# Turning edge sums during the mask pass, and keeping 16-bit masks for a later pass, in a graph-network kernel

## The diff under test

**Edge sums.** The eight chunks of the first pass use banks 3 and 4, and 0 and 1, in turn, so TensorE no longer waits for ScalarE at a chunk's end. A new `edge_columns(q)` makes the seven column values of a chunk directly: `sums` is the stationary side and `sel` the moving one, four matmuls of seven columns. It runs at the third group of the next chunk, and for the last chunk behind it. Slope, difference and scaling then run once over all tiles in column form, and two transposes of 128 x 96 give `edge_rows` for the stores. ScalarE's copy sums each chunk's count of negatives through `accum_out`, and VectorE reduces eight numbers instead of 4096.

**Masks.** In the pass over the maxima both 16-bit masks are stored to DRAM (`mask_d`, 64 x 512 KB) by GpSimd, in tile order, between its other duties. Each maker of a mask waits, before it writes its one buffer again, until its earlier stores have landed. The even mask is `is_le` instead of `is_equal`. The last maximum pass loads these 64 masks instead of the 64 float pieces, into the ring's slots; ScalarE has no part in it. VectorE puts the diagonal back into the block of 32 of the 64 masks, and the fused operation's output has two buffers, with a wait for the one before last.

```diff
-        not_positive = [at(R + 82 + 4 * i, HALF, dt=BF16) for i in range(2)]
-        masked_src = at(R + 90, HALF)
+        not_positive = [at(8 * slot, HALF, dt=BF16) for slot in range(G)]
+        masked_src = [at(R + 82, HALF), at(R + 90, HALF)]
...
+        mask_d = nc.dram_tensor("mask_d", (STEPS, P, HALF), BF16, kind="Internal").ap()
...
-                                load(p, i + 4 * half, g, natural[...])
+                    for n in range(STEPS):
+                        sp.wait_ge(freed[n % G], n // G + used[p] + 1)
+                        sp.dma_start(not_positive[n % G], mask_d[n]).then_inc(loaded[n % G], 16)
...
+                    for g in range(G):
+                        if g == q:
+                            pool.wait_ge(loaded[4 + q % 4], ...)
+                            pool.tensor_tensor(d, d, not_i..., ALU.mult)
+                        n = G * q + g
+                        if g % 2:
+                            pool.wait_ge(S["no_edge_ready"], n // 2 + 1)
+                            pool.dma_start(mask_d[n], not_positive_edge).then_inc(S["odd_mask_stored"], 16)
+                        else:
+                            pool.wait_ge(S["even_mask_ready"], n // 2 + 1)
+                            pool.dma_start(mask_d[n], no_edge).then_inc(S["even_mask_stored"], 16)
+                        if g == 2 and q:
+                            pool.wait_ge(S["support_copied"], q + 1)
+                            pool.dma_start(sup_d[:, q * CH:(q + 1) * CH], sup_c)...
...
+            def edge_columns(q):
+                pe.wait_ge(S["sums_copied"], 2 * q + 2)
+                for t in range(B * q, B * q + B):
+                    last = pe.matmul(banks[6][:, 8 * t:8 * t + 7], sums[:, t * P:(t + 1) * P], sel[:, 0:7], start=True, stop=True)
+                last.then_inc(S["edge_cols_summed"], 1)
...
+                    if g == 2 and q:
+                        edge_columns(q - 1)
+            edge_columns(Q - 1)
+            for part in range(2):
+                pe.wait_ge(S["edge_values_scaled"], part + 1)
+                last = pe.transpose(banks[7][0:HEADS * T, part * P:(part + 1) * P], nmf[:, part, :], ident[:])
...
+                                settle(dve, "dve_settled")
+                                with dve.If(i) if part == 0 and g == 0 else nullcontext():
+                                    dve.wait_ge(S["even_mask_stored"], i * 64 + (128 * part + 8 * g))
+                                    settle(dve, "dve_settled")
+                                settle(dve, "dve_settled")
+                                link(v.tensor_scalar(no_edge, half_rows, 0.0, None, ALU.is_le))
+                                v.sem_inc(S["even_mask_ready"], 1)
...
+            ch(v.tensor_copy(ecol[:, :, 0:7], linear))
+            ch(v.scalar_tensor_tensor(ecol[:, :, 0:7], ecol[:, :, 0:7], SLOPE, linear, ALU.mult, ALU.max))
...
-                        dve.wait_ge(S["signs_ready"], i * G + (4 * G * half + g + 1))
-                        settle(dve, "dve_settled")
-                        ch(v.tensor_tensor_reduce(masked_src, not_positive[g % 2], ...))
-                        v.sem_inc(S["signs_used"], 1)
+                    dve.wait_ge(loaded[g], 16 * (used[PASS_GATMAX] + B * half + t // G + 1))
+                    if t // (T // 2) == half:
+                        ch(v.scalar_tensor_tensor(d, ident[:], sc(3)[:, t:t + 1], d, ALU.mult, ALU.add))
+                    if n >= 2:
+                        dve.wait_ge(freed[(n - 2) % G], used[PASS_GATMAX] + (n - 2) // G + 2)
+                    v.tensor_tensor_reduce(masked_src[t % 2], not_positive[g], ...).then_inc(freed[g], 1)
```

More of the change, by code:

```diff
@@ L299, in _ @@
                 elif p == PASS_GATMAX:
[L301 to L306, removed]
+                    sp.wait_ge(S["even_mask_stored"], 16 * (STEPS // 2))
+                    sp.wait_ge(S["odd_mask_stored"], 16 * (STEPS // 2))
+                    for n in range(STEPS):
+                        sp.wait_ge(freed[n % G], n // G + used[p] + 1)
+                        sp.dma_start(not_positive[n % G], mask_d[n]).then_inc(loaded[n % G], 16)
                     for n in range(STEPS):
@@ L503, in _ @@
             pe.wait_ge(S["const_loaded"], 16 * N_LOADS)
-            with pe.Fori(0, Q) as q:
+            def edge_columns(q):
[3 more added lines that the diff above has]
+                last.then_inc(S["edge_cols_summed"], 1)
+            for q in range(Q):
+                plus, minus = banks[(3, 0)[q % 2]], banks[(4, 1)[q % 2]]
                 for g in range(G):
@@ L840, in _ @@
                                 act.wait_ge(S["blocks_cleared"], i * G + (2 * G * (part // 3) + g + 2))
+                            settle(act, "act_settled")
+                            with act.If(i) if part == 0 and g == 0 else nullcontext():
+                                act.wait_ge(S["odd_mask_stored"], i * 64 + (128 * part + 8 * g))
+                                settle(act, "act_settled")
                             settle(act, "act_settled")
@@ L1007, in _ @@
             act.activation(rows[0:T, :], banks[2][0:T, 0:P], ACT.Copy).then_inc(S["gat_rows_ready"], 1)
-            for _ in range(2):
-                act.sem_inc(S["signs_used"], 1)
-            for half in range(2):
-                with act.Fori(0, 4) as i:
-                    for g in range(G):
-                        act.wait_ge(loaded[g], i * 16 + 16 * (used[PASS_GATMAX] + 4 * half + 1))
-                        act.wait_ge(S["signs_used"], i * G + (4 * G * half + g + 1))
-                        settle(act, "act_settled")
-                        act.activation(not_positive[g % 2], ring[g], ACT.Relu, bias=ones[:], scale=-STEEP)\
-                            .then_inc(S["signs_ready"], 1)
-                        act.wait_ge(S["signs_ready"], i * G + (4 * G * half + g + 1))
-                        act.sem_inc(freed[g], 1)
             act.wait_ge(S["gat_cols_turned"], 3)
@@ L1253, in _ @@
+            edge_values = nmf[:].rearrange("p a (h t) -> p a t h", h=HEADS)
+            v.tensor_scalar(edge_values[:, 0], ecol[:, :, 0:HEADS], -NEAR_UNIT, None, ALU.mult).then_inc(S["edge_values_scaled"], 1)
+            tt(ecol[:, :, 4:7], ecol[:, :, 4:7], ecol[:, :, 0:HEADS], ALU.subtract)
+            v.tensor_scalar(edge_values[:, 1], ecol[:, :, 4:7], -NEAR_UNIT, None, ALU.mult).then_inc(S["edge_values_scaled"], 1)
             at_count = slice(NEG0, NEG0 + 1)
-            ch(v.tensor_reduce(flag[at_count, :], sums[at_count, :], AX.X, ALU.max))
+            dve.wait_ge(S["sums_copied"], 2 * Q)
@@ L1255, in _ @@
+            ch(v.tensor_reduce(flag[at_count, :], negatives[at_count, :], AX.X, ALU.max))
             ts(flag[at_count, :], flag[at_count, :], 1.0, None, ALU.min)
```

130 lines of the change are left out of this document (48 added, 82 removed).

## The program it belongs to

```python
# first layer, each of three heads; N = 4096, H = 128
hW = h @ W
hp = (node_adj > 0).astype(hW.dtype) @ hW
hm = (node_adj < 0).astype(hW.dtype) @ hW
e_plus  = leaky_relu(concatenate([hp, hm], axis=1) @ a, 0.2)[:, 0]
e_minus = leaky_relu(concatenate([hm, hp], axis=1) @ a, 0.2)[:, 0]
att = where(edge_adj > 0, e_plus[None, :], NEG_INF)   # diagonal of edge_adj is zero
att = where(edge_adj < 0, e_minus[None, :], att)
att = softmax(att, axis=1)
head = att * edge_adj @ hW
# third layer
scores = a_src[None, :] + a_dst[:, None]
mask = (adj > 0)                                      # diagonal of adj is kept
s = where(scores > 0, scores, 0.2 * scores) * mask
s = s - max(s, axis=1)
e = exp(s) * mask
out = elu((e / (sum(e, axis=1) + 1e-8)) @ h)
```

## The kernel as it stood

| | us |
|---|---|
| median of three runs | 2973.37 |
| the profiled execution | 2981.2 |
| its span, first to last instruction | 2979.5 |
| TensorE busy / share of the span | 2198.4 / 74% |
| VectorE busy / share | 2044.6 / 69% |
| ScalarE busy / share | 1635.5 / 55% |
| GpSimd busy / share | 63.1 / 2% |
| DMA | 638.31 MB, mean 214 GB/s |
| mean granted TensorE clock | 0.868 |

### One profiled run, no edit

How to read it: one execution, slowest core, us unless ns; L and a number is a source line. 1 busy time by engine, 2 the same in 40 slices (tenths; PEclk the granted TensorE clock), 3 DMA queues, 4 the chain that set the end, 5 groups by cost and what they waited for, 6 DMA issues and landing times.

```text
span 2979.5 us, 20773 instructions
## 1 busy us (share of the span) xinstructions
PE 2198.4 (74%) x5969; PEld 942.8 (32%) x5969; DVE 2044.6 (69%) x2432; ACT 1635.5 (55%) x1518; POOL 63.1 (2%) x88
## 2 busy tenths in 40 slices
PE   4565355444689999999987499900079995999998
PEld 3112122111334444444433244400023332444443
DVE  7986999999769888888956645568889995100000
ACT  0004888988767777777736534357678884100000
POOL 1000000000000000000000000000000000000000
PEclk9757677777799999999998699955589997999999
DMA  7995577776533323332130188859966662989894
GB/s 249 387 389 211 213 277 283 265 267 250 208 115 108 102 99 127 105 107 99 57 141 0 34 288 271 282 212 383 362 227 228 212 230 95 307 297 307 298 311 166
DMA packets 167552, 638.31 MB, mean 214 GB/s; under 512 B 10778, under 2 KB 15178, under 8 KB 115882
## 3 DMA queue, kind: packets, MB, share of 16 engines
q1 hardware_dynamic: 161408, 606.41, 58.2%
q0 software_dynamic: 6064, 30.92, 2.7%
HBM read 630.80 MB, written 6.49 MB: 214 GB/s over the span
## 4 chain that ended last, share of the span: by engine, by line
PE 60%; DVE 15%; issue 13%; ACT 4%; SPq 3%; DMA 3%; DVEq 1%; POOL 0%; ACTq 0%; POOLq 0%
PE bank L585 22%; PE bank L750 15%; PE bank L710 8%; PE bank L658 8%; DVE arena L1361 7%; SPq L265 3%; PE bank L715 2%; DMA arena<-in_adj 1%; PE bank L550 1%; PE bank L573 1%; DVE arena L1222 1%; PE bank L605 1%; DVE arena L1147 1%; PE bank L606 1%; DVE arena L1346 1%
## 5 line engine op out<-in xcount | busy, mean ns | idle before, releaser
L585 PE MATMUL bank<-arena 128*128 128x512 f32 x1536 | 661.0, 593 | 13.6 <-DVE arena L1446 13.6
L750 PE MATMUL bank<-arena 128*128 128x512 f32 x1024 | 443.7, 594 | 29.3 <-ACT arena L1099 29.3
L550 PE MATMUL bank<-arena 128*128 128x512 f32 x512 | 249.4, 649 | 284.9 <-ACT arena L856 246.8
L1361 DVE CUSTOM_DVE_ANT_0 arena<-arena 128x2048 f32<-128x2048 bf16 x192 | 432.8, 2304 | 25.0 <-ACT arena L849 19.1
L1446 DVE TENSOR_TENSOR arena<-arena 128x2048 f32<-128x2048 f32 x192 | 433.4, 2284 | 4.0 <-ACT arena L891 2.1
L849 ACT ACTIVATE arena<-arena,nmx 128x2048 f32<-128x2048 f32 x192 | 384.3, 2002 | 61.0 <-DVE nmx L1361 47.2
L585 PEld LDWEIGHTS bank<-arena 128*128 128x128 f32 x1536 | 292.4, 190 | 381.9 <-issue 381.5
L891 ACT ACTIVATE arena<-arena 128x2048 f32<-128x2048 f32 x128 | 244.4, 1910 | 142.7 <-DVE arena L1435 142.7
L1673 DVE TENSOR_TENSOR arena<-arena,bank 128x512 f32<-128x512 f32 x8 | 5.3, 685 | 416.3 <-PE bank L732 416.3
L750 PEld LDWEIGHTS bank<-arena 128*128 128x128 f32 x1024 | 194.3, 191 | 269.6 <-issue 239.9
L710 PE MATMUL bank<-arena 128*128 128x512 f32 x512 | 239.4, 611 | 22.4 <-DVE arena L1641 22.4
(11 more groups left out here) (237 smaller groups left out, 2187.7 us busy)
## 6 DMA issues: line engine op xcount, KB each, us to landing
arena<-in_adjT SPq DMA_DIRECT2D x384, 1024.0 KB, 5.3
arena<-in_adj SPq DMA_DIRECT2D x192, 1024.0 KB, 5.2
arena<-e_d POOLq DMA_DIRECT2D x6, 1024.0 KB, 10.4
arena<-nm_d POOLq DMA_DIRECT2D x6, 1024.0 KB, 7.0
arena<-gat_d POOLq DMA_DIRECT2D x6, 1024.0 KB, 8.5
arena<-in_x SPq DMA_DIRECT2D x4, 512.0 KB, 7.1
hT_d<-arena POOLq DMA_DIRECT2D x1, 2048.0 KB, 6.6
sup_d<-arena POOLq DMA_DIRECT2D x8, 256.0 KB, 4.7
```

The lines of the kernel that those rows point to most:

```text
L550: last = pe.matmul(banks[2][:], H[:, t, :], groups[4 + g % 4][:, b, :], start=(t == 0), stop=(t == T - 1))
L585: last = pe.matmul(banks[B * half + b][:], hW[:, t, h * C:(h + 1) * C], probs[k % 4][:, b * CH:(b + 1) * CH], start=(t == 0 and h == 0), s ...
L750: last = pe.matmul(banks[B * half + b][:], stationary[:, t, :], ring[slot][:, b * CH:(b + 1) * CH], start=(t == 0), stop=(t == T - 1))
L1361: v.tensor_tensor_reduce(logits[k % 3], mask, e_row, FAR_UNIT, FAR, ALU.add, ALU.min, nmx[:, k:k + 1]).then_inc(S["logits_ready"], 1)
```

## Forecast, written ahead of the run

VectorE was taken to bound both maximum passes, loads the first pass, a chain of small steps the edge sums. Terms -28 + 12 - 19 = -35 from 2973.4 us gave 2938 us, range 2918 to 2957.

## On the chip

The kernel now needs 1.2% less time.

The changed kernel takes 2943.2 us (median of four runs, 2937.4 to 2946.5). The ratio to the kernel before is 0.9883 (95% interval 0.9868 to 0.9898), that is 35 us less; the plain medians, 2973.4 and 2943.2, differ by 30 us. Its profiled run took 2943.5 us with a span of 2941.7; the span before was 2979.5, so the two traces differ by 37.8 us. TensorE's mean granted clock is 0.868 in both.

A forecast was written before the change was run, and what follows sets the result against it.

The forecast's parts named there:

- Part A: Edge sums, between first pass and maximum pass: seven of eight slices turned during the following chunk; -28 us, bounds -31 and -23.
- My own bound, 4.77: Edge sums: the store's issue to landing, if it costs what the old store did, 4.77 us; part of the -23 bound.
- the drain: Edge sums: the maximum pass's first loads still draining 1.6 us into the broadcast; 1.0 us added.
- Part B: Maximum pass storing its masks: 13 us bookkeeping, 1.6 absorbed at load waits, 1 traffic; +12 us, bounds 0 and +25.
- The 1 us of traffic: Maximum pass: 33.5 MB of mask stores delaying loads 0.5 us at six chunks, less what is absorbed; net +1.
- The round trip: Maximum pass: an even mask's buffer back in 8 to 10 us, of 14.65 us available; cover of 5 us.
- Part C: Last maximum pass: plain steps 2.21 us, repaired 2.75, stage -17; broadcast ahead -2.5; -19 us, bounds -9 and -21.
- (1): Rival: bookkeeping in the maximum pass is hidden, Part B near 0 to +3; 2928 us, chance 0.17.
- (2): Rival: maximum pass pays +25 to +35, stores crowding loads and GpSimd's work slowing VectorE; about 2955 us, chance 0.14.
- 3: Rival: mask buffer returns late in the maximum pass, kernel slower than before; 3013 us at a 17 us return; chance 0.06.
- 4: Rival: last maximum pass keeps its 2.68 us step although the waits are gone; 2967 us, chance 0.03.
- 5: Rival: edges gain only -20, broadcast queued behind draining loads or register work 5.62; 2946 us, within the forecast's 0.58.

The follow-up runs named there:

- B alone: Kernel before, with the masks stored and waited for, old edge sums and old last maximum pass; ratio 1.0054, maximum pass 533.9 us.
- its bookkeeping: Against the run with B alone: GpSimd raises the two semaphores itself instead of storing masks, same waits and increments; ratio 1.0045 to the kernel before, pass 533.1 us.
- held prefetch: Changed kernel with SyncE's maximum-pass loads, from the third row group on, held until the first edge-sum broadcast has landed; ratio 0.9873 to the kernel before.

## Afterwards

### Why the prediction was right, point by point

Forecast 2938 us, measured 2943.2. The forecast ratio was 2938 / 2973.4 = 0.9881, the measured one is 0.9883. The 5 us between the absolute times are the base: a ratio of 0.9883 stands for a kernel before of 2978.0 us. Its four runs on record with the result took 2971.2 to 2978.6, and beside the experiments its median was 2976.9 to 2978.9. I had subtracted the sum from a median of three runs that lay low. That the two ratios agree to 0.0002 is luck: the interval is 0.0015 to each side, and the three parts below hold errors that cancel.

**Part A, -28 forecast, -28.2 measured, with errors inside that cancel.** The last copy begins 2.8 us earlier than in the trace of before (220.94 against 223.75). The change isn't shown to do this: in the run with B alone it began at 222.57, in the one with its bookkeeping at 221.08, both with the old edge sums, and in the other traces with the new ones at 220.8 to 223.0. Counted from the copy, the way to the first maximum's diagonal fell from 50.4 us to 25.0, by 25.4 where I had 27.8. Over the eight kernels with A and no held prefetch the first maximum's diagonal is at 245.4 to 247.4, mean 246.5, where I had 246.4. From the copy to the store's issue: 5.5 us, forecast 6.0. From the store's issue to the broadcast's: 7.2, forecast 4.7. This is the term that was mis-sized. I had taken the 2.35 us of a store with the same shape, which met the ends of two loads and of a support store: 237 GB/s from its issue on, and next to nothing in the last microsecond. The new store met the maximum pass's first loads in full flow, 387 GB/s on average from 226 to 234 us. The held prefetch shows the cause: 1.8 us without them, 5.2 with. My own bound, 4.77, was the nearer by chance: that was a store of three long rows, and it met nearly idle queues (14 GB/s from 256 to 263 us). From the broadcast's issue: 12.3, forecast 12.0 with 1.0 for the drain. Whether the drain is what costs it is not shown: the other seven kernels with A and no held prefetch took 11.1 to 12.1 us here, the three with it held 10.9 to 12.1.

**Part B, +12 forecast, +13.2 measured, with one term missing.** The price was 0.4 us a pair of bookkeeping. Where a maximum stands ahead the gaps grew by 0.35 + 0.10 = 0.45; where the clearing of the diagonal does, in half of the pairs, by 0.21 + 0.10. The pass grew by 12.8 us between its first and last maximum: 6.8 ahead of the even masks, 2.9 ahead of the maxima, 0.4 in the masks themselves, and 2.7 in maxima that got longer. The first three, with the 1.2 us that the load waits absorbed (4.4 to 3.2; I had 1.6), are 11.3 us, or 0.35 a pair. The 1 us of traffic can't be told from nothing. The 2.7 us I had put at nothing: I had asked what the new place of GpSimd's diagonal work does to TensorE, but not what it does to VectorE. In both kernels GpSimd's clearing mostly waits for the maximum beside it first and then holds up the next one; before, five maxima took over 2.5 us, in the changed kernel six, and each of these six took 3.23 or 3.24. Added up over the pass, the time above 2.29 is 2.9 and 3.4 us in the two traces with GpSimd's old order and 4.9 to 6.6 in the twelve with the new one. One such pair from the trace of before:

```profile
635.63 2.14 POOL L383 TENSOR_TENSOR arena<-arena,not_i 128x512 f32<-128x512 f32 x1 [67.06 <-DMA arena<-in_adjT]
...
636.68 3.24 DVE L1361 CUSTOM_DVE_ANT_0 arena<-arena 128x2048 f32<-128x2048 bf16 x1
```

So the +12 came near because a price a little too high made up for a missing term. The round trip was as reckoned: stores landed in 7 us, up to 10.3, where twice the 3.8 of 256 KB is 7.6. Only the 3 to 4 us that I gave the odd mask in the paragraph on traffic was too short. VectorE's maxima weren't disturbed by GpSimd's issues (0.53 us each, beside maxima of 2.29). None of the 64 issues fell on a mask's tensor_scalar, so what the prediction says of that case was not tested.

**Part C, -19 forecast; -21.1 in the pass, -4.2 ahead of it, +1.8 behind.** The plain step is 2.21 as forecast. The repaired step is 2.60 and not 2.75: the repair is 0.35 instead of 0.29, but the maximum starts 0.04 us after it, where I had added 0.25 for a completion. 32 x 0.15 = 4.8, about the stage's difference (158.7 to 154.1). The broadcast met an empty system and took 4.8 us from issue to first work, a saving of 4.2 where I had 2.5. Not seen by me: with maxima quicker and the ring freed by them, SyncE's 1 MB loads for the attention are now still landing while the next row store is under way, and it lands in 3.9 us instead of 1.8. The last of the eight was on its way from 2116.46 to 2123.78, the store left at 2120.05; before, that load had landed at 2158.11 and the store left at 2158.92. The experiments bear this out: with the last steps at 2.21 us it landed in 4.7, at 2.84 in 3.1, at 3.40 in 1.8. From the last maximum to the attention's first matmul it is 24.6 us instead of 22.8. This is the same collision as in A, a small store on the path behind large prefetches, and I counted it at neither place.

**The rest.** I expected no stage between to change. They are 1.9 and 0.5 us longer (the second is less than the 1.8 above, so something else there is 1.3 shorter). The first of them took 1167.3 to 1174.1 us in the fourteen traces, none of which changes it, so these are not explained further.

**Rivals.** The run with no stores speaks against both of the first two: its pass is 12.7 us longer than before, so the bookkeeping isn't hidden (1), and only 0.9 us shorter than with stores, so these don't crowd the loads (2). The other half of rival 2, that GpSimd's work slows VectorE, did happen, for 2.7 us. 3 is refuted by the run with twice the stores. 4 by the steps of 2.21. 5 was half right: the store, not the broadcast, did queue behind the draining loads, for 3 us, and other terms paid for it.

### What to carry to other kernels

A completion wait and a few no-op increments between two operations of the engine that bounds a stage are paid, here 0.35 us for a wait with its increment and 0.08 us for an increment alone; over one stage they came to about 11 us, where 33.5 MB of extra stores came to less than equal passes differ by. An operation moved to another place on a second engine has to be priced against what will then run beside it: here that was 2.7 us. A small store on the critical path should be priced by what else is in the queues at that moment, not by its bytes: this one took 1.8 or 5.2 us. And before a prefetch is held back for it, look at what is issued next: where that is a broadcast of megabytes, the held loads collide with that instead.

### What the runs showed of the hardware that I had not expected

- GpSimd and VectorE took turns on whole operations: a 0.60 us operation of GpSimd took 2.72 us beside a 2.29 us maximum, and 4.72 us when two maxima followed each other without a gap. The maxima kept their 2.29 us where they came first; where GpSimd came first, they took 3.23 or 3.24 us, six times in the changed kernel's pass over the maxima.
- With the stores doubled the pass moved 371 GB/s, at a DMA share of 0.95, and was no longer than equal passes at 309 GB/s are:

```profile
248.00:786.00 538.00, 258.93 (x501) 106.80 (x499) 483.98 (x452) 463.44 (x420) 86.98 (x142) 0.74 0.95 371
```

- A maximum starts 0.04 us behind the repair that writes a part of its input, although the wait for the repair's completion stands in between; between two maxima the same kind of wait, with one increment, costs 0.35 us. Why they differ was not tried.
